# A one-core language tower: the set-up's sines, scale sums, weight splits and GpSimd library load rearranged

## The edit

- Frequency rows are stored as quarters: the first 64 columns of all six rows and the last 64 of the last row (448 columns) are reduced modulo 2 pi; the other 320 columns, whose arguments are small, are not. ScalarE forms the arguments. The reduction runs position tile by position tile.
- The weighted sum of six sine and cosine rows is made on TensorE, by fp32 matmuls with `identity * coefficient`; VectorE makes those six diagonals.
- Levels are finished after the reduction; GpSimd clears the scan buffers; the buffers for this move to another tensor.
- The MLP weights are loaded before `setup_done`, and split in eight pieces of 512 columns in steps 0 and 1. The wqkv high half is made later on ScalarE.
- An all-reduce of one zero column is done on GpSimd at the start; the one ahead of the gated stage is gone.
- Small loads are reordered, some are issued from ScalarE's queue.

```diff
+        w_raw = carve("x", [W1 + HC * D], F32)
+        diag_c = carve("work", [NS, P], F32)
...
@@ sync
+            load(w_raw[:, 0:W1]..., w1T..., "hidden_in")
+            load(w_raw[:, W1:]..., w2T..., "hidden_in")
+            load(tokb[:, 0, 0, :], x[0:1, :].to_broadcast([P, S]), "tok_in0")
+            load(tokb[0:LV, 0, 1, :], x[0:1, :].to_broadcast([LV, S]), "tok_in0")
+            sp.wait_ge(sem("parts"), PARTS["levels"])
+            load(lev_dram, lev_i[:, :], "lev_out")
+            sp.wait_ge(sem("lev_out"), 16)
+            load(tokb[LV:P, 0, 1, :], lev_dram[0:1, :].to_broadcast([P - LV, S]), "tok_in0")
...
@@ tensor
+            pe.wait_ge(sem("diag_c"), NS)
+            for k in range(NT):
+                pe.wait_ge(sem("sines"), 2 * k + 2)
+                for n in range(NS):
+                    for half in range(2):
+                        at = n if half == 0 else (NS + 1 + n if n < NS - 1 else NS)
+                        mm = pe.matmul(bank2[k][:, half * HALF:(half + 1) * HALF], diag_c[:, n, :], sc[:, k, at, :], ...)
+                mm.then_inc(sem("pos_sum"), 1)
@@ scalar, set-up
+            for k in range(NT):
+                for dst, src in (... three slices of fr ...):
+                    A(dst, src, ACT.Identity, scale=cols[:, k:k + 1]).then_inc(sem("arg"), 1)
...
+            for k in range(NT):
+                act.wait_ge(sem("pos_sum"), k + 1)
+                A(pos_hl[:, 0, k], bank2[k][:, 0:D], ACT.Copy).then_inc(sem("pos_hi"), 1)
             act.wait_ge(sem("wqkv_in"), 16)
             A(wqkv_hl[:, 0], w_qkv_raw, ACT.Copy, scale=WEIGHT_UP).then_inc(sem("weights_hi"), 1)
@@ scalar, attention_act
+                if isinstance(t, int) and t == 1:
+                    hidden_high(3, 5)
...
+                if isinstance(t, int) and t in (0, 1):
+                    hidden_high(0 if t == 0 else 5, 3 if t == 0 else PARTS_W)
...
-                if isinstance(t, int) and t == 1:
-                    act.wait_ge(sem("hidden_in"), 32)
-                    for hl, raw in ((w1_hl, w1_raw), (w2_hl, w2_raw)):
-                        A(hl[:, 0], raw, ACT.Copy, scale=WEIGHT_UP).then_inc(sem("weights_hi"), 1)
@@ vector, set-up
-            for step in reduction:
-                for k in range(NT):
-                    after(dve, "sin_arg", count - 1)
-                    step(arg[:, k, :], turns[:, k, :]).then_inc(sem("sin_arg"), 1)
+            for k in range(NT):
+                for n in range(NS // NT * k, NS // NT * (k + 1)):
+                    TS(diag_c[:, n, :], ident[:, :], small[:, COEF + n:COEF + n + 1], None, ALU.mult)
+                dve.wait_ge(sem("arg"), 3 * k + 3)
+                for step in reduction:
+                    after(dve, "sin_arg", count)
+                    step(arg[:, k, 0:HOT], turns[:, k, 0:HOT]).then_inc(sem("sin_arg"), 1)
...
-                        ins = STT(out=pos_tab[:, k, :], in0=sc[:, k, n, :], scalar=small[:, COEF + n:COEF + n + 1],
-                                  in1=pos_tab[:, k, :], op0=ALU.mult, op1=ALU.add)
...
+            for k in range(NT):
+                dve.wait_ge(sem("pos_hi"), k + 1)
+                link(TT(pos_hl[:, 1, k], bank2[k][:, 0:D], pos_hl[:, 0, k], ALU.subtract))
@@ vector
+            def hidden_low_parts(lo, hi):
+                for n in range(lo, hi):
+                    after(dve, "weights_hi", n + 2)
+                    STT(out=w_hl[:, 1, n * PART:(n + 1) * PART], in0=w_raw[:, n * PART:(n + 1) * PART], scalar=WEIGHT_UP,
+                        in1=w_hl[:, 0, n * PART:(n + 1) * PART], op0=ALU.mult, op1=ALU.subtract)
...
                 if isinstance(t, int) and t == 1:
-                    split_weight(2, wo_hl, w_o_raw)
-                    split_weight(3, w1_hl, w1_raw)
-                    split_weight(4, w2_hl, w2_raw)
+                    hidden_low_parts(5, PARTS_W)
+                    split_weight(PARTS_W + 2, wo_hl, w_o_raw)
+                if isinstance(t, int) and t == 0:
+                    hidden_low_parts(0, 3)
@@ gpsimd
+            pool.memset(qs[:, 10:11], 0.0).then_inc(sem("reduce_ready"), 1)
+            pool.wait_ge(sem("reduce_ready"), 1)
+            pool.partition_all_reduce(qs[:, 11:12], qs[:, 10:11], P, ABSMAX).then_inc(sem("reduce_ready"), 1)
             pool.wait_ge(sem("setup_done"), 1)
...
-            pool.wait_ge(sem("amax_all"), 1)
-            pool.partition_all_reduce(qs[:, 11:12], qs[:, 0:1], P, ABSMAX).then_inc(sem("reduce_ready"), 1)
```

More of the change, by code:

```diff
@@ L187, in bank_of @@
             return bank1[(len(JOBS) * u + JOB_NAMES.index(job)) % 4]
-        w1_hl = carve("hw", [2, DC, HC * P], F16)
-        w2_hl = carve("hw", [2, HC, D], F16)
+        W1 = DC * HC * P
+        w_hl = carve("hw", [2, W1 + HC * D], F16)
+        w1_hl = [w_hl[:, hl, 0:W1].rearrange("p (c n) -> p c n", c=DC) for hl in range(2)]
+        w2_hl = [w_hl[:, hl, W1:].rearrange("p (c n) -> p c n", c=HC) for hl in range(2)]
         tok16 = sb("tok16", [B, S], I32)
[L194 to L197, removed]
         lev_i = sb("lev_i", [B, S], I32)
@@ L235, in language_tower @@
         qk_f = [carve("work", [2, DC, S], F32) for _ in range(2)]
+        room["work"] = stack_at + 2 * PAIRS * S
+        room["work"] += 8 * S
+        scan_a = carve("work", [S, 2], F32, B)
+        scan_b = carve("work", [S, 2], F32, B)
+        scan_o = carve("work", [S, 2], F32, B)
+        lev_acc = carve("work", [6, S], F32, B)
+        diag_c = carve("work", [NS, P], F32)
         room["work"] = stack_at + 2 * PAIRS * S
@@ L295, in language_tower @@
         SIN_STEPS = 2 * 6
+        QUARTER = HALF // 2
+        PARTS = {"softmax": 1, "freqs": 2, "coef": 3, "scales": 4, "levels": 5, "table": 6}
+        HOT = (NS + 1) * QUARTER
         CONST_PARTS = 7
@@ L328, in load @@
                 sp.dma_start(dst, src).then_inc(sem(name), 16)
+            load(small[:, SW:SW + 5], scale_w.unsqueeze(0).to_broadcast([P, 5]), "small_in")
+            load(fr, freqs.rearrange("s h -> (s h)").unsqueeze(0).to_broadcast([P, NS * HALF]), "freqs_in")
+            load(ident[:, :], identity, "ident_in")
             load(tok16[:, :], x, "tok16_in")
[L331 to L341, removed]
+            load(op_sb[:, :], op_rows, "prec_in")
+            load(prec_raw[0:prec_emb.shape[0], :], prec_emb, "prec_in")
+            sp.wait_ge(sem("zeros"), 1)
             load(raw_tab[:, 0, :], table[0:P, :], "tab_in")
@@ L371, in attention_dma @@
                     return
[L372 to L376, removed]
+                if not (isinstance(t, int) and t == 0):
+                    token_dma(t + 1, (u + 1) % 2)
             def hidden_dma(t, u, part=ALL):
@@ L420, in split_mm @@
                 return mm
-            pe.wait_ge(sem("tab_in"), 80)
+            pe.wait_ge(sem("prec_in"), 32)
             pe.matmul(bank1[0][:, 0:D], op_sb[0:7, :], prec_raw[0:7, :], start=True, stop=True
                       ).then_inc(sem("prec_mm"), 1)
+            pe.wait_ge(sem("diag_c"), NS)
[4 more added lines that the diff above has]
+                        at = n if half == 0 else (NS + 1 + n if n < NS - 1 else NS)
+                        mm = pe.matmul(bank2[k][:, half * HALF:(half + 1) * HALF], diag_c[:, n, :], sc[:, k, at, :],
+                                       start=(n == 0 and half == 0), stop=(n == NS - 1 and half == 1))
+                mm.then_inc(sem("pos_sum"), 1)
             pe.wait_ge(sem("setup_done"), 1)
@@ L603, in hidden_pe @@
                             for c in range(DC):
-                                mm = split_mm(dst, [w1_hl[:, hl, c, i * P:(i + 1) * P] for hl in range(2)],
+                                mm = split_mm(dst, [w1_hl[hl][:, c, i * P:(i + 1) * P] for hl in range(2)],
                                               [x2T[w][hl][:, c, :] for hl in range(2)], c == 0, c == DC - 1)
@@ L623, in hidden_pe @@
                                           [hid_hl[u][hl][:, c, k * P:(k + 1) * P] for hl in range(2)],
-                                          [w2_hl[:, hl, c, :] for hl in range(2)], c == 0, c == HC - 1)
+                                          [w2_hl[hl][:, c, :] for hl in range(2)], c == 0, c == HC - 1)
                         if s == B - 1 and k == 0:
@@ L728, in _ @@
             A = nc.scalar.activation
-            act.wait_ge(sem("softmax_in"), 1)
-            A(small[:, SW:SW + 12], small[:, SW:SW + 12], ACT.Exp).then_inc(sem("softmax_exp"), 1)
+            act.dma_start(small[:, CW:CW + 5], comb_w.unsqueeze(0).to_broadcast([P, 5])).then_inc(sem("small_in"), 16)
+            act.dma_start(cols[:, :], columns).then_inc(sem("freqs_in"), 16)
+            act.dma_start(fadj, freq_adj.unsqueeze(0).to_broadcast([P, HALF])).then_inc(sem("freqs_in"), 16)
+            for at, src in ((CLIP, clip_x), (CLIP + 1, clip_down)):
+                act.dma_start(small[:, at:at + 1], src.unsqueeze(0).to_broadcast([P, 1])).then_inc(sem("clip_in"), 16)
@@ new lines, in _ @@
+            act.wait_ge(sem("parts"), PARTS["softmax"])
```

(70 more changed lines are left out.)

100 lines of the change are left out of this document (48 added, 52 removed).

## What the kernel has to compute

```python
def _L0_tok_ref(token_ids, symbol_table, level_emb, prec_emb, scale_weights, freq_adjust, comb_weights):
    ...
    _, lv = jax.lax.scan(step, zeros, (opens.T, closes.T))      # bracket depth, 0 .. 3
    hierarchy = level_emb[lv.T] * 0.15
    precedence = prec_emb[prec_ids] * op_mask[..., None] * 0.2
    arg = pos[None, :, None] / scales[:, None, None] * div      # scales 1, 2, 4, 8, 16
    pe = _interleave_sincos(arg)
    multiscale = jnp.einsum('k,ksd->sd', jax.nn.softmax(scale_weights), pe) * 0.1
    freqs = base * 1.25 * freq_adjust                           # base = 10000 ** (-j / 128)
    adaptive = _interleave_sincos(pos[:, None] * freqs)
    cw = jax.nn.softmax(comb_weights)
    return cw[0]*adaptive + cw[1]*precedence + cw[2]*hierarchy + cw[3]*multiscale + cw[4]*symbol_table[tok]

h = tok(x)
h = h + attention(layernorm(h), ...)     # 16 heads, 64 features, then w1/w2: 256 -> 1024 -> 256 with GELU
h = h + gated(layernorm(h), ...)         # 8-bit fake quantisation by the largest magnitude of the whole tensor
```

## Baseline

| what | before |
|---|---|
| time, median of 3 runs | 564.13 us (563.41 to 564.31) |
| the profiled execution's own time | 563.78 us |
| its span | 561.9 us |
| mean granted TensorE clock | 0.972 |
| busy over the span: PE / DVE / ACT / POOL | 84% / 85% / 70% / 50% |
| 0 to 31 us: PE / DVE / ACT / POOL busy | 1.22 / 24.64 / 10.88 / 3.40 us |
| 46 to 59 us: PE / DVE / ACT / POOL busy, granted clock | 8.18 / 8.02 / 10.43 / 2.46 us, 0.88 |
| 453 to 469 us: PE / DVE / ACT / POOL busy, granted clock | 8.49 / 6.79 / 7.63 / 4.00 us, 0.72 |
| forming the arguments, DVE L1006, 2 x 768 columns | 1.15 us |
| scale sums, DVE L1058 and L1061, 12 x 256 columns | 0.62 + 4.04 us |
| levels in int32 done (DVE L995 ends) | at 6.85 us |
| four fp32 transposes of 128x128, PE L470, at 39.56 us | 1.12 us |
| w1 and w2, 1 MB each, issue to landing | 5.0 and 7.6 us |
| wqkv, 768 KB, issue to landing | 7.8 us |

### Profiler output for the unedited kernel

The page is one execution under the profiler, slowest core; times in us unless marked ns, Lnnn a source line. Parts: engine busy times, 40 slices in busy tenths (PEclk is TensorE's granted clock), DMA queues, the critical chain, the costliest instruction groups (busy, mean ns, idle before and its releaser), DMA issues. The chain is left out here.

```text
span 561.9 us, 15553 instructions
## 1 busy us (share of the span) xinstructions
PE 472.0 (84%) x5932; PEld 375.9 (67%) x5932; DVE 475.7 (85%) x1001; ACT 391.1 (70%) x602; POOL 279.5 (50%) x334
## 2 busy tenths in 40 slices
PE   0036999999999999979889999999999647887686
PEld 0025787888888888768778988988998522332343
DVE  7845799989999999975677999998888838999997
ACT  1627887888888888767545787685576456885893
POOL 2012458888887888887463454453543304442000
PEclk9999899999999999998999999999999959999799
DMA  5350000000001100000032000100000000000134
GB/s 137 78 179 28 20 22 22 21 20 19 19 26 24 54 8 2 2 22 22 0 108 99 36 20 20 39 20 20 20 20 1 2 1 1 0 0 0 38 113 149
DMA packets 17457, 20.09 MB, mean 36 GB/s; under 512 B 2389, under 2 KB 14466, under 8 KB 17410
## 3 DMA queue, kind: packets, MB, share of 16 engines
q1 hardware_dynamic: 17410, 19.46, 11.3%
HBM read 11.05 MB, written 4.21 MB: 27 GB/s over the span
## 5 line engine op out<-in xcount | busy, mean ns | idle before, releaser
L1139 DVE SCALAR_TENSOR_TENSOR work<-work,bank 128x1024 f32<-128x1024 f32 x64 | 76.5, 1215 | 18.0 <-ACT work L764 16.2
L419 PE MATMUL bank<-work,hid_w 128*128 128x256 f16 x768 | 86.5, 273 | 2.4 <-DVE work L1322 1.5
L866 ACT ACTIVATE work<-bank,b_c 128x256 f32<-128x256 f32 x128 | 52.4, 468 | 49.6 <-PE bank L419 49.6
L419 PE MATMUL bank<-hid_w,work 128*128 128x256 f16 x768 | 86.3, 273 | 0.0
L419 PEld LDWEIGHTS bank<-work,hid_w 128*128 128x128 f16 x768 | 74.7, 98 | 12.1 <-DVE work L1322 2.5
L419 PEld LDWEIGHTS bank<-hid_w,work 128*128 128x128 f16 x768 | 75.2, 98 | 8.5
L1477 POOL TENSOR_TENSOR rstd<-veps,mhalf 128x2 f32<-128x2 f32 x64 | 54.2, 847 | 38.7 <-DVE veps L1286 18.5
L764 ACT ACTIVATE work<-bank,cols 128x1024 f32<-128x1024 f32 x32 | 33.9, 1110 | 31.7 <-PE bank L536 31.7
L1254 DVE TENSOR_TENSOR work<-work 128x1024 f16<-128x1024 f32 x32 | 47.5, 1484 | 9.5 <-ACT work L871 9.4
L419 PE MATMUL bank<-work,wqkv_hl 128*128 128x256 f16 x384 | 49.7, 282 | 4.9 <-DVE work L1160 4.9
L1547 POOL TENSOR_TENSOR work<-work,b_r 128x512 f32<-128x512 f32 x16 | 21.3, 1334 | 60.9 <-DVE work L1333 60.9
(11 more groups left out here) (216 smaller groups left out, 1135.8 us busy)
## 6 DMA issues: line engine op xcount, KB each, us to landing
work<-x_all SPq DMA_DIRECT2D x16, 256.0 KB, 2.3
out_h<-x_all SPq DMA_DIRECT2D x7, 512.0 KB, 2.9
tokb<-in_x SPq DMA_DIRECT2D x16, 128.0 KB
tokb<-in_x SPq DMA_DIRECT2D x16, 122.0 KB
x_all<-in_w1T SPq DMA_DIRECT2D x1, 1024.0 KB, 5.0
x_all<-in_w2T SPq DMA_DIRECT2D x1, 1024.0 KB, 7.6
h_all<-in_wqkvT SPq DMA_DIRECT2D x1, 768.0 KB, 7.8
work<-in_w_down SPq DMA_DIRECT2D x1, 704.0 KB, 6.8
```

Of the source, the lines that this page charges most:

```text
L419: mm = pe.matmul(dst, lhs[a], rhs[b], start=first and n == 0, stop=last and n == 2)
L866: A(hid[k][:, g, :], bank2[k][:, g * S:(g + 1) * S], ACT.Gelu, scale=1.0 / WEIGHT_UP, bias=b1_c[:, c:c + 1]).then_inc(sem("gelu"), 1)
L1139: STT(out=f, in0=f, scalar=1.0, in1=bank2[k][:, :], op0=ALU.min, op1=ALU.max).then_inc(sem(name), 1)
```

## Expected

The prediction took three places to be bound by chains of waits rather than a full engine: set-up 5.8, MLP weights 4.2 and gated stage 2.4 us, sum 12.4, so 564.13 - 12.4 = 551.7 us, range 547 to 557.

## Timing with the edit

New time over old: 0.9833, so faster.

The changed kernel took 554.41 us (median of 4 runs, 553.38 to 555.63); the kernel before took 563.96 us (median of 4). The ratio is 0.9833, with a 95% interval of 0.9814 to 0.9853: 9.5 us faster. The forecast was 551.7 us, in a range of 547 to 557. The profiled execution of the changed kernel took 553.39 us, with a span of 551.6 us, against 563.78 and 561.9 before. Its trace is thus 10.3 us shorter and is one of the two quick ones among the four; the other two spans were 553.7 and 553.8 us.

What follows compares the result with a forecast made beforehand.

Steps and rivals of the forecast that it cites:

- Set-up: Chain before tile 0's one-hot comparison, which started at 30.84 us: tokens ready at 25 us, 5.8 us saved.
- Arithmetic alone would finish near 23 us: Before tile 0's comparison: with shorter reduction and sums moved off VectorE, the arithmetic by itself would end near 23 us.
- some 3 us follow the last cosine: Position sums on TensorE: twelve fp32 matmuls per position tile, priced from four such in 1.12 us, add some 3 us.
- Levels stored behind 2 MB of weights: Levels made after the reduction, near 19 us instead of 6.85, their store issued behind MLP weights; tokens ready at 25 us.
- The feared 8 us: Other side: levels wait for weight loads, GpSimd's code load is held up, tile 0 starts 8 us later; 565.5 us, slower 0.04.
- The weight split: MLP weights before tile 1's key product: split in eight pieces, TensorE's 4.37 us stand shrinks, 4.2 us saved.
- In eight pieces the split fits gaps: Steps 0 and 1: pieces fit gaps, x1T halves ready near 51 us, TensorE goes on at about 52.1.
- The gated stage: GpSimd's 7.45 us stand after its first all-reduce costs VectorE 2.38 us; moving the load to the start saves 2.4 us.
- The early load: GpSimd's code load, moved to the start of the kernel, was taken to be hidden there.
- Both shifts reach the end: Pipeline after the MLP weight split is steady, so the 5.8 and 4.2 us saved before it carry to the end.

## Looking back

### Why the prediction was right on the sign and the range, and 2.9 us too large

The main cause of the gain is three chains of waits made shorter, and a long steady part that carries the lead unchanged to the end. Each was put back by itself. With only the MLP weight split put back as two pieces at the end of step 1, the kernel took 558.79 us, 4.4 us more than the changed kernel's 554.41, and TensorE stood 4.12 us before tile 1's key product again. With only the six scaled sums of the position table put back on VectorE, it took 557.50 us, 3.1 us more, and tile 0's comparison, with which the pipeline starts, came at 31.01 us, as late as in the kernel before (30.84). With only the GpSimd all-reduce put back ahead of the gated stage, it took 555.69 us, 1.3 us more, which by the times alone is not clear of the changed kernel; the traces put its cost at 1.7 to 2.2 us there (66.36 us instead of 64.18 to 64.65 for the gated pass). The forecast was 12.4 us; 9.5 were measured in the medians, and 10.3 between the two profiled spans.

- Set-up, forecast 5.8 us with the comparison at 25. This is the term that was mis-sized: the comparison started at 27.25 us in the first trace, 3.6 us earlier than before. In a second trace of the same kernel it started at 25.13, 5.7 us earlier, of which 5.3 were left at step 1. "Arithmetic alone would finish near 23 us" holds only with the token load in its old place. The diff moves this 16 KB load from first to fourth, behind 384 KB of frequencies, and VectorE has its first work at 7.64 us instead of 2.57. With that one load moved back to the front, the last cosine ended at 18.68 us instead of 21.22 and 20.47, and the comparison started at 23.90 us. The prediction read the diff's arithmetic and passed over its load order.
- Within it, "some 3 us follow the last cosine" was 4.8 us in the first trace and 3.4 in the second. The row used for the price was of another kind: four transposes of 128x128 in 1.12 us, 0.28 us each. The 24 products leave 48 records and took 8.37 us in the first trace and 7.03 in the second, 0.35 and 0.29 us each, and the second position tile's queued behind the first's. In the five traces with all 24, the block begins at 11 to 12 records in 2 us and goes on at 18 to 21, and where it quickened differs from trace to trace. With 16 of the 24 left out the comparison came at 24.65 us, though the time hardly moved (553.96 us).
- Levels stored behind 2 MB of weights, forecast ready at 25 us: about right in size, but not what held the comparison. By the time the levels were stored, at 21.72 us, the weights had landed (19.0), the store's waiter went on at 23.18, and some 1.5 us from there to the landing, as with the token load in front (22.44 to 23.90), give 24.6 (an estimate). They become the bound once the rest is earlier: with the token load in front, VectorE waits 0.46 us for them. The feared 8 us did not come. The 7.5 us between the store at 7.30 and its waiter at 14.82 in the kernel before, which the prediction cites for its estimate, do not show the store's length: the SyncE queue issued fourteen other loads in between. The timeline of the kernel before has:

```profile
8.19 3.68 SPq L328 DMA_DIRECT2D pw<-in_proj  x8
...
14.32 0.43 SPq L328 DMA_DIRECT2D b_c<-in_b  x1
```

- The weight split, forecast 4.2 us: the wait of 4.37 us is gone, and putting the split back costs 4.4 us in the medians and 3.6 between the profiled spans, but not in the way forecast. "In eight pieces the split fits gaps" is wrong: in steps 0 and 1 the pieces cost 2.0 us (16.87 us from the comparison to step 1's normalisation, against 14.83 with the split in two pieces at the end of step 1). GpSimd's few-element instructions, on which the next normalisation waits, take 1.26 us instead of 0.74, 0.79 instead of 0.51 and 1.36 instead of 0.50 beside VectorE's split, 1.7 us together. What the sum did not have either is that the key product's twelve matmuls, after the wait, took 2.74 us and now take 1.47. The pieces read two SBUF tensors. The Trainium skill, "SBUF — State Buffer", section "Who interferes with whom", says that a VectorE instruction with two SBUF inputs contends with a GpSimd instruction that reads SBUF; the trace agrees in kind, and no run here separated that from another cause.
- The gated stage, forecast 2.4 us: the lead grew by 2.8 between the scaled input and the maximum of the products. GpSimd's idle of 7.45 us is gone, its first instruction there starts 0.08 us after its input. So the forecast was right there. The early load was hidden too: GpSimd is next needed at 31.58 us. Ahead of the all-reduce GpSimd stood idle for 6.03 us in the kernel before, and for 5.95 where it was put back. The Trainium skill, "GPSIMD Engine Reference", section "Instruction dispatch", gives approximately 6 us for the load at the first call of a freshly loaded kernel, with the wait for an event taken off. The traces here do not show that length: VectorE wrote the all-reduce's input 2.15 us into both idle times, which leaves 3.9 and 3.8 us, and in the changed kernel the early all-reduce starts at 5.39 us, 0.13 us behind the instruction ahead of it.
- "Both shifts reach the end" held over the steady part: from step 2 to the gated input the kernel before needs 389.8 us, the changed one 390.0. It failed at both ends. Between two traces of the changed kernel, 1.7 us of a 2.1 us earlier start were gone by step 2; TensorE's slower matmuls are seen there (tile 0's second four in 0.90 us instead of 0.60, tile 1's 32 feature matmuls in 1.92 instead of 1.06). And the down product gave 0.6 us back, which the sum did not have. In the windows around its start, the kernel before:

```profile
524.00:528.00 4.00, 3.91 (x24) 2.60 (x24) 3.83 (x9) 3.97 (x3) 0.00 (x0) 0.64 0.00 0
528.00:532.00 4.00, 3.49 (x27) 2.00 (x24) 3.93 (x6) 3.89 (x2) 0.00 (x0) 1.00 0.01 5
```

and the changed one, where the same work starts 10.9 us earlier:

```profile
513.00:517.00 4.00, 3.81 (x19) 2.55 (x20) 3.83 (x10) 3.97 (x2) 0.00 (x0) 0.50 0.00 0
517.00:521.00 4.00, 4.00 (x27) 2.01 (x26) 3.44 (x5) 3.89 (x3) 0.00 (x0) 0.82 0.00 0
```

  The granted clock comes back to full later after the same idle stretch of 7.07 us. All eight traces agree with that as the cause of the 0.6 us. Where the clock is back at full 6.0 to 6.4 us after the maximum of the products (three traces, the kernel before among them), the rest takes 41.1 us; where it is back after 7.6 us, 41.5; where after 8.5 to 9.0 us (four traces, both of the changed kernel among them), 41.7 to 42.1. No run changed the clock alone.

The other 0.8 us between the spans' 10.3 and the medians' 9.5 is that two of the four runs were 2 us longer. Their cause stays open.

### What to carry to other kernels

In a set-up chain, read the order of the loads as carefully as the arithmetic: a 16 KB load that moved behind a broadcast of 384 KB delayed VectorE's first work by 4.2 to 6.0 us, and moving it back ended the last cosine 1.8 to 2.5 us earlier, which the forecast lacked. In a kernel like this one, whose steady part has no slack, a pause in the pipeline's first steps is worth about its full length at the end (4.12 us of wait, 4.4 us of time), so a block of weight preparation should be cut up; but cut pieces are not free, since they run beside small instructions of another engine on which the next tile waits. Price a new instruction by a row of its own kind, and at the speed that TensorE has at that place.

### What was not expected of the hardware

- GpSimd pays on both sides of the first all-reduce: 6.03 us ahead of it and 7.45 us before the next ordinary instruction (5.95 and 6.77 us where it was put back). Of these times 2.15 us passed before the all-reduce had its input, and 3.3 us before the next instruction had its own (written at 459.63 us; GpSimd's idle time began at 456.32). With the all-reduce at 5.39 us no idle time is seen ahead of it, and what follows it lies under set-up.
- Small GpSimd instructions took up to 2.7 times as long (1.36 against 0.50 us) beside VectorE's weight split.
- The granted clock of the profile reads 1.00 for 24.7 to 28.2 us both where tile 0's first four matmuls took 1.01 us (four of the six rows left out of the sum) and, in the same stage of the changed kernel, where they took 0.60: early in the span the durations tell of a slow TensorE and the clock's row does not. The fp32 products show the same: 11 records in 2 us and then 19, both at a row of 1.00.
- The landing of the token load, issued at 2.12 us each time, gave VectorE its start anywhere from 6.78 to 8.52 us in six traces of kernels that issue it fourth.
